# Cross-attention and a mixture of experts: tokens routed in two parts, the last stage by pairs of batches among the second part's tiles

### Which function is being tuned?

```python
x = x + cross_attention(layernorm(x), ctx)          # per batch: 128 queries, 128 keys
n = layernorm(x)
scores = sigmoid(n @ gate_w + gate_b)               # 16 experts
values, experts = top_k(scores, 2); values /= sum(values)
every = (silu(n @ wg[e]) * (n @ wu[e])) @ wd[e]     # only the two chosen are needed
x = x + n + mlp(n; shared weights) + values[0] * every[experts[0]] + values[1] * every[experts[1]]
```

### What was edited?

The 128 batches are routed in two parts, 104 and 24 batches, each with DRAM regions, counters, tables and tiles of its own: 208 + 16 = 224 tiles and 48 + 16 = 64 tiles, 288 in all. The first part's table is built by VectorE inside attention's steps (two small operations to a step), the expert weights are loaded there too, and the first ten tiles are issued among attention's last steps. The last stage takes pairs of batches; while tiles 230 to 292 are issued, 52 of the 64 pairs are issued among them, the other 12 follow. The shared expert's products are formed already transposed (weights stationary, 256 tokens streamed), so that no transpose of the hidden rows is left. The residual with the normalised token is one ScalarE operation in place of a VectorE sum. The gathers read their row numbers from the whole table, without a copy for each batch, into eight buffers of each kind in place of four. Tile stores go from ScalarE's queue to SyncE's. In the tile pipeline the down product comes four steps behind the load in place of three, several PSUM tiles are single in place of double, and ScalarE evicts the down product in place of VectorE.

```diff
-    REGION = TOKENS
-    TILES = TOP_K * TOKENS // P + E
+    PARTS = 2
+    SPLIT = 104
+    FIRST = (0, SPLIT)
+    COUNT = (SPLIT, BATCHES - SPLIT)
+    REGION = tuple(n * P for n in COUNT)
+    PART_TILES = tuple(TOP_K * n + E for n in COUNT)
+    TILES = sum(PART_TILES)
+    LAG = 4
+    PAIRS = BATCHES // 2
+    DRAIN = BATCHES + LEAD
+    EARLY = 10
+    LAST0 = PART_TILES[0] + LAG + 2
+
+    def for_attention(step, tile_step):
+        for i in range(DRAIN + EARLY // 2):
+            step(Batch(0, i, BATCHES, 8))
+            if i >= DRAIN:
+                for n in range(2 * (i - DRAIN), 2 * (i - DRAIN) + 2):
+                    tile_step(Batch(0, n, TILES, TURN))
+
+    def for_experts_and_last(tile_step, last_step):
+        taken = 0
+        for n in range(EARLY, TILES + LAG + 1):
+            tile_step(Batch(0, n, TILES, TURN))
+            due = max(0, n + 1 - LAST0) * (SPLIT // 2) // (TILES + LAG + 1 - LAST0)
+            for q in range(taken, due):
+                last_step(Batch(0, q, PAIRS, 4))
+            taken = due
+        for q in range(taken, PAIRS + 4):
+            last_step(Batch(0, q, PAIRS, 4))
...
 # GpSimd
-            rows_for_gather(Batch(0, 0, BATCHES, 4))
-            def last_step(i):
-                n = i.before(-1)
-                after(pool, S["gather_row_done"], i)
-                after(pool, S["part2_done"], i.before(4))
-                if n.exists():
-                    rows_for_gather(n)
+            def gather(i):
+                part = part_of(i)
+                if i.number in FIRST:
+                    pool.wait_ge(S["shift_done"], (part + 1) * (4 * E + 2))
+                    for n in range(4):
+                        pool.wait_ge(ye_out[n], (TILE0[part] + PART_TILES[part]) // 4 * 16)
+                after(pool, S["part2_done"], pair_of(i.before(8)))
                 for k, (dst, signal) in enumerate(((first, first_in), (second, second_in))):
...
+                    column = i.number * TOP_K + k
+                    g.indirect_dma_start(dst[i.slot8], None, ys_dram[part][:, :], bass.IndirectOffsetOnAxis(
+                        ap=out_row[:, column:column + 1], axis=0)).then_inc(signal[i.slot8], 16)
...
 # ScalarE, last stage
-                    a.activation(centred[i.slot][:], x1_back[i.slot4][:], ACT.Identity, bias=of_batch(i, 2)
-                                 ).then_inc(S["centred_done"], 1)
...
+                    for j in range(2):
+                        b = of_pair(i, j)
+                        m = a.activation(xn3[i.slot][:, j, :], x1_back[i.slot4][:, j, :], ACT.Identity,
+                                         bias=of_batch(b, 2), scale=of_batch(b, 3))
+                    m.then_inc(S["xn3_done"], 1)
+                    after(act, S["part_done"], i.before(4))
+                    for j in range(2):
+                        b = of_pair(i, j)
+                        m = a.activation(both[b.slot8][:], x1_back[i.slot4][:, j, :], ACT.Identity,
+                                         bias=of_batch(b, 2), scale=of_batch(b, 4))
+                    m.then_inc(S["both_done"], 1)
...
 # TensorE, last stage
-                    t_(pe_h[h.slot], hsh[h.slot][:], ident[:]).then_inc(S["hsh_turned"], 1)
...
-                    for c in range(DC):
-                        m = mm(pe_gu[t.slot], xn3_t[t.slot][:, c, :], gu_sb[:, c, :], c == 0, c == DC - 1)
+                    for n in range(2):
+                        for c in range(DC):
+                            m = mm(pe_gsh[:, n * 2 * P:(n + 1) * 2 * P], gu_sb[:, c, n * I:(n + 1) * I],
+                                   xn3_t[t.slot][:, c, :], c == 0, c == DC - 1)
                     m.then_inc(S["gsh_made"], 1)
```

More of the change, by code:

```diff
@@ L68, in quad_of, with pair_of, of_pair @@
     return Batch(batch.turn, batch.offset // 4, batch.batches // 4, batch.unroll // 4)
+def pair_of(batch):
+    return Batch(batch.turn, batch.offset // 2, batch.batches // 2, batch.unroll // 2)
+def of_pair(pair, j):
+    return Batch(pair.turn, 2 * pair.offset + j, 2 * pair.batches, 2 * pair.unroll)
 def after_first(engine, *events):
@@ L104, in xattn_moe_kernel @@
     HC = 4
-    REGION = TOKENS
-    TILES = TOP_K * TOKENS // P + E
-    TC = -(-TILES // P)
+    PARTS = 2
[4 more added lines that the diff above has]
+    PART_TILES = tuple(TOP_K * n + E for n in COUNT)
+    TILE0 = (0, PART_TILES[0])
+    TILES = sum(PART_TILES)
+    TC = tuple(-(-n // P) for n in PART_TILES)
     TURN = 8
-    TURNS = TILES // TURN + 1
+    TURN0 = (0, PART_TILES[0] // TURN)
+    TURNS = (PART_TILES[0] // TURN, PART_TILES[1] // TURN + 1)
+    assert all(n % TURN == 0 for n in PART_TILES) and SPLIT % 4 == 0
     assert E & (E - 1) == 0, "an expert's digit has whole bits"
-    DIGITS = (TURN + 2) // 2
+    LAG = 4
+    DIGITS = (TURN + LAG) // 2
     DIGIT_BITS = (E - 1).bit_length()
     FILLS = 4
-    LOADS = 6
-    TABLE_STEPS = 16
-    STAIR_STEPS = 4
+    TABLE_STEPS = 20
+    COLUMN_STEPS = 16
     QUAD = 4 * P
@@ L119, in xattn_moe_kernel, with part_of @@
     SLOTS = H // 2
-    xs_dram = nc.dram_tensor("expert_in", [E * REGION, D], fp32).ap()
-    ys_dram = nc.dram_tensor("expert_out", [TILES * P, D], fp32).ap()
+    PAIRS = BATCHES // 2
+    DRAIN = BATCHES + LEAD
+    EARLY = 10
+    LAST0 = PART_TILES[0] + LAG + 2
+    def part_of(batch):
+        return int(batch.number >= SPLIT)
+    def for_attention(step, tile_step):
[14 more added lines that the diff above has]
+            last_step(Batch(0, q, PAIRS, 4))
+    xs_dram = [nc.dram_tensor(f"expert_in{n}", [E * REGION[n], D], fp32).ap() for n in range(PARTS)]
+    ys_dram = [nc.dram_tensor(f"expert_out{n}", [PART_TILES[n] * P, D], fp32).ap() for n in range(PARTS)]
     x1_dram = nc.dram_tensor("after_attention", [TOKENS, D], fp32).ap()
@@ L164, in xattn_moe_kernel @@
         minus_half = sb("minus_half", [P, 1])
-        region_start = sb("region_start", [P, E])
+        region_start = sb("region_start", [P, PARTS, E])
         slot_all = sb("slot_all", [P, BATCHES, TOP_K])
         expert_all = sb("expert_all", [P, BATCHES, TOP_K])
-        kept = sb("kept", [P, BATCHES, 4])
+        kept = sb("kept", [P, BATCHES, 5])
         gate_all = kept[:, :, 0:TOP_K]
-        seen = sb("seen", [P, E], bf16)
+        seen = [sb(f"seen{n}", [P, E], bf16) for n in range(PARTS)]
         def two(name, shape, dt=fp32):
@@ L235, in xattn_moe_kernel @@
-        expert_row = sb("expert_row", [1, TURN * (TURNS + 2)])
-        row_tab = sb("row_tab", [1, TC * P], i32)
+        rows_of, tiles, tiles_end, final, full, back = (
+            two(name, [P, E]) for name in ("rows_of", "tiles", "tiles_end", "final", "full", "back"))
+        count_int, tiles_int = two("count_int", [P, E], i32), two("tiles_int", [P, E], i32)
+        edge, jump = two("edge", [P, 2, E + 1]), two("jump", [P, 2, E + 1])
+        out_shift = two("out_shift", [P, E + 1])
+        shift_part = [sb(f"shift_part{n}", [P, COUNT[n] * TOP_K]) for n in range(PARTS)]
@@ new lines, in xattn_moe_kernel @@
+        shifted = [sb(f"shifted{n}", [P, COUNT[n] * TOP_K]) for n in range(PARTS)]
+        ones_e = sb("ones_e", [P, E])
+        last_tile = two("last_tile", [P, 1])
+        tile_iota = [sb(f"tile_iota{n}", [P, TC[n]]) for n in range(PARTS)]
+        per_tile = [sb(f"per_tile{n}", [P, 3, TC[n], E]) for n in range(PARTS)]
+        sums = [sb(f"sums{n}", [P, 3, TC[n]]) for n in range(PARTS)]
+        table_col = [sb(f"table_col{n}", [P, 2, TC[n]]) for n in range(PARTS)]
+        turn_tab = sb("turn_tab", [1, 2 * sum(TURNS)], i32)
@@ L237, in xattn_moe_kernel @@
+        packed = [[sb(f"packed{g}_{n}", [1, TURNS[g], 2]) for n in range(2)] for g in range(PARTS)]
+        expert_row = sb("expert_row", [1, TURN * (sum(TURNS) + 2)])
+        row_tab = [sb(f"row_tab{n}", [1, TC[n] * P], i32) for n in range(PARTS)]
         zeros = sb("zeros", [P, D])
@@ L242, in carved @@
             return tiles if len(shape) == 2 else [a.rearrange("p (c t) -> p c t", c=shape[1]) for a in tiles]
-        xe, xe_t = carved(v_room, 0, 4), carved(v_room, 4 * D, 2, (P, DC, P))
-        te, ge, he, he_t = (carved(v_room, 6 * D + 2 * n * I, 2, (P, I)) for n in range(4))
-        tsh, gsh, hsh, hsh_t = (carved(v_room, 10 * D + 2 * n * I, 2, (P, I)) for n in range(4))
-        out_row = sb("out_row", [P, BATCHES * TOP_K], u32)
[L249 to L257, removed]
+        xe = x_sb
+        xe_t = [room[:, :, 2 * P:3 * P] for room in xn_t]
+        te, ge = ([room[:, n, 3 * P:3 * P + I] for room in xn_t] for n in range(2))
+        he, he_t = (carved(k_room[0], 2 * n * I, 2, (P, I)) for n in range(2))
+        ye = carved(k_room[0], 4 * I, 4)
+        tsh, gsh, hsh_t = (carved(v_room, 4 * n * I, 2, (P, 2 * I)) for n in range(3))
+        out_row = sb("out_row", [P, BATCHES * TOP_K], u32)
+        pair = (P, 2, D)
+        first, second = carved(q_room[0], 0, 8), carved(q_room[1], 0, 8)
+        xn3, part = carved(k_room[1], 0, 2, pair), carved(k_room[1], 4 * D, 2, pair)
```

(237 more changed lines are left out.)

353 lines of the change are left out of this document (132 added, 221 removed).

### What does the profiler show before the change?

How to read it: one execution, slowest core, us unless ns; L and a number is a source line. 1 busy time by engine, 2 the same in 40 slices (tenths; PEclk the granted TensorE clock), 3 DMA queues, 4 the chain that set the end, 5 groups by cost and what they waited for, 6 DMA issues and landing times.

```text
span 1944.7 us, 59892 instructions
## 1 busy us (share of the span) xinstructions
PE 1797.0 (92%) x17573; PEld 1279.3 (66%) x17573; DVE 1549.1 (80%) x6269; ACT 1031.5 (53%) x2593; POOL 918.8 (47%) x1507
## 2 busy tenths in 40 slices
PE   5999999999999999999999599999999988787776
PEld 3666666666666666666666477777777765454454
DVE  4899999999999999999998766666666657777777
ACT  2566666666666666666665233333333336566664
POOL 2355555555555555555554493000000008888887
PEclk8999999999999999999999799999999999999999
DMA  6766666666666666666665544444444446676666
GB/s 188 197 193 183 192 179 192 179 184 192 183 180 191 186 187 185 181 190 182 191 170 172 162 143 151 153 151 150 152 152 150 151 141 192 195 203 200 199 200 179
DMA packets 255198, 345.16 MB, mean 177 GB/s; under 512 B 36388, under 2 KB 222117, under 8 KB 246693
## 3 DMA queue, kind: packets, MB, share of 16 engines
q1 hardware_dynamic: 191140, 238.53, 42.4%
q0 software_dynamic: 24576, 67.14, 12.4%
q10 hardware_dynamic: 39168, 35.67, 5.3%
HBM read 194.40 MB, written 146.80 MB: 175 GB/s over the span
## 4 chain that ended last, share of the span: by engine, by line
PE 51%; issue 20%; POOL 17%; DMA 9%; DVE 2%; POOLq 0%; SPq 0%; ACT 0%; DVEq 0%; ACTq 0%
PE b L1036 24%; PE ps_s L1036 17%; DMA q_room<-expert_out,gather_row 6%; POOL q_room L561 6%; POOL expert_in L485 4%; PE ps_s L1205 3%; POOL mv L472 3%; POOL x_res L510 2%; PE b L1217 2%; PE b L1114 2%; POOL spare_pool L467 1%; PE b L1078 1%; DMA expert_out<-k_room 1%; POOL gather_row L547 1%; PE b L1100 1%
## 5 line engine op out<-in xcount | busy, mean ns | idle before, releaser
L472 POOL TENSOR_TENSOR mv<-ve,minus_half 128x1 f32<-128x1 f32 x256 | 142.7, 557 | 411.9 <-DVE ve L730 411.3
L760 DVE TENSOR_REDUCE neg_max<-ps_s 128x8 f32<-128x1024 f32 x256 | 300.3, 1216 | 5.3 <-PE ps_s L1036 5.3
L1036 PE MATMUL ps_s<-eg_sb,v_room 128*128 x1088 | 284.3, 384 | 1.9 <-DVE v_room L982 0.7
L583 ACT ACTIVATE probs<-ps_s 128x1024 f32<-128x1024 f32 x256 | 248.2, 1021 | 71.1 <-PE ps_s L1036 71.1
L485 POOL DMA_INDIRECT expert_in<-xn,slot_int x256 | 258.9, 1011 | 45.4 <-issue 45.3
L561 POOL DMA_INDIRECT q_room<-expert_out,gather_row x256 | 251.2, 981 | 59.3 <-issue 51.3
L547 POOL COPY gather_row<-out_row 128x2 uint32<-128x2 uint32 x128 | 29.3, 229 | 415.0 <-DMA expert_out<-k_room 414.4
L1036 PEld LDWEIGHTS ps_s<-eg_sb,v_room 128*128 128x128 f32 x1088 | 185.9, 191 | 24.6 <-issue 10.4
L571 ACT ACTIVATE v_room<-ps_s 128x256 f32<-128x256 f32 x272 | 104.5, 384 | 175.5 <-PE ps_s L1205 160.9
L975 DVE COPY v_room<-b 128x128 f32<-128x128 f32 x272 | 79.2, 291 | 137.2 <-PE b L1217 135.8
L1036 PE MATMUL b<-ed_sb,v_room 128*128 x544 | 163.7, 383 | 0.1
(11 more groups left out here) (166 smaller groups left out, 4136.0 us busy)
## 6 DMA issues: line engine op xcount, KB each, us to landing
v_room<-expert_in SPq DMA_DIRECT2D x272, 128.0 KB, 2.1
expert_out<-k_room ACTq DMA_DIRECT2D x272, 128.0 KB, 1.9
k_room<-halves SPq DMA_DIRECT2D x128, 256.0 KB, 4.0
q_room<-halves SPq DMA_DIRECT2D x128, 256.0 KB, 3.8
halves<-qk_hi SPq DMA_DIRECT2D x192, 128.0 KB, 2.1
x_sb<-in_x SPq DMA_DIRECT2D x128, 128.0 KB, 3.1
c_t<-in_ctx_t SPq DMA_DIRECT2D x32, 512.0 KB, 4.3
halves<-qk_lo SPq DMA_DIRECT2D x128, 128.0 KB, 2.1
```

The source lines that it names most:

```text
L472: g.tensor_tensor(target[b.slot][:, 2:3], source[b.slot][:], minus_half[:], ALU.pow).then_inc(done, 1)
L583: a.activation(probs[s.slot][:, pair:pair + 2, :, :], ps_s[:, pair:pair + 2, :].rearrange("p r (c t) -> p r c t", c=HC), ACT.Exp, scale=DH ...
L760: v.tensor_reduce(neg_max[s.slot][:, pair:pair + 2, :], ps_s[:, pair:pair + 2, :].rearrange("p r (c t) -> p r c t", c=HC), axis=AX.X, op=A ...
L1036: return t.matmul(dst, left, right, start=first, stop=last, skip_group_check=shared)
```

### How fast was the old version?

| | |
|---|---|
| median time | 1947.54 us |
| the profiled execution's own time | 1946.58 us |
| its span in the profile | 1944.7 us |
| TensorE busy | 1797.0 us, 92% of the span |
| VectorE busy | 1549.1 us, 80% |
| ScalarE busy | 1031.5 us, 53% |
| GpSimd busy | 918.8 us, 47% |
| granted TensorE clock, mean | 0.984 |
| moved by DMA | 345.16 MB, mean 177 GB/s |

### Faster or slower?

The kernel now needs 7.9% more time.

The changed kernel takes 2101.28 us (four runs, 2098.8 to 2105.65) against 1947.88 us: a ratio of 1.0787, interval 1.076 to 1.0814. It is 153 us slower, where 1845 us was forecast.

A forecast was written before the change was run, and what follows sets the result against it. TensorE was to bound the tiles, nearly every engine and DMA the mixed stretch: tiles to 1489 us, 52 pairs 281 to 1770, end to 1838, attention's extra operations 4, outside the span 2: 1845 us, range 1812 to 1888.

The forecast's parts named there:

- Up to the first pair: Attention's end and first tiles: tile 0 near 1095 us, tile 10 near 1112, 214 more at 1.76 us to 1489.
- The mixed stretch: 52 pairs beside the last 64 tiles: everything nearly full at once, 5.4 us a pair, 281 us, to 1770.
- The strongest way to the other side: Pairs among tiles: in-order streams do not overlap, 7.5 us a pair, 390 us, time 1954 us; chance of slower 0.04.
- The end: After the 52 pairs: last 48 gathers wait for the second part's stores, 58 us, landing and end 10: 1838.

### Why was the prediction wrong?

The main cause: in the stretch where pairs stand among tiles, each pair's residual rows are read from DRAM in the very step that uses them, by the SyncE stream, which by then is tied to TensorE's progress through the tiles. The read takes 4.5 us (median) and in most rounds nothing hides it: ScalarE waits for it 209.7 us in all. With that read issued two pairs earlier and nothing else changed, the kernel takes 1858.0 us in place of 2101.3; one pair earlier, 1861.4.

**Up to the first pair: nearly right.** The forecast had tile 0 at about 1095 us, tile 10 at about 1112 and the first 224 tiles done at 1489. TensorE takes up tile 0 at 1094, tile 10 at 1121 and tile 224 at 1497: the early tiles took longer than forecast (from 1094 to 1113 us TensorE worked 15.5 of 19 us, at a granted clock of 0.73), and from tile 10 on a tile takes the 1.76 us of the forecast. The first pair is issued eight tiles later than the forecast had it, so the mixed stretch begins at 1512 us, 23 us late. The table built inside attention costs nothing that shows: TensorE's work up to 1085 us is 1055.5 us, before the change 1056.6.

**The mixed stretch: the step that failed.** The forecast added up each engine's busy time for a pair and its 1.23 tiles (TensorE up to 5.8 us, GpSimd 4.8, VectorE 4.5, ScalarE 4.3, DMA 4.6) and took 5.4 us a pair, 281 us for 52, because everything would be nearly full. In that sum the wait for a pair's residual rows stood at nothing, since it never asked when each input is issued. Measured from 1512 us to the start of the last 48 gathers, the 52 pairs took 518 us, 10.0 us each. As a bound the sum was good: with the read two pairs ahead the same 52 pairs took 279 us, 5.4 us each, with TensorE 94% busy. That it fits to 2 us is in part luck, since eight of the 64 tiles that it counted in this stretch came before it. Before the change, the last stage's reads stood in a SyncE stage of their own, where a read waited only for its buffer, four batches back, and for results of earlier batches; the in-order interleaving put the wait for TensorE's transposes, a tile store and a result store before each of them, and closed the circle.

**Where the 239 us went.** Between the span as changed (2097 us) and with the read two pairs ahead (1858 us) lie 239 us, all behind 1512 us. From there to the end, TensorE's idle time falls from 202 to 42 us and its busy time from 383 to 304 us. So 160 us are idle time, and 79 us are the same products taking longer. That all of the 79 us come from the clock was not shown, but it fell: in one round of the changed kernel the four transposes of a pair take 1.12 us with the clock granted at 0.50, in another 0.66 us at 1.00, the two levels of 1.2 and 2.4 GHz. Over the mixed stretch the granted clock is 0.82 as changed, with an idle time of TensorE of 4.2 us on average in 42 waits for a pair's rows, and 0.98 with the read ahead. The Trainium skill, "TensorE: Matmul & The Clock Gate", section "HAM oscillation — how this bites in real kernels", describes a loop in which a DMA wait in every round sends the array back to its lower clock; this trace agrees, by the 0.82.

**The strongest way to the other side** was priced as no overlap at all, 7.5 us a pair and 1954 us. The real outcome went past it. A run with all pairs behind the tiles, that is with no overlap, took 1946.0 us, as long as the kernel before; here the closed circle is worse than the serial order. In it TensorE does the work of tiles and pairs one after the other and waits for the normalised rows on top, 177 us in all; with the pairs in a stage of their own that wait is 8.6 us.

**The end: right.** For the last 48 gathers and the landing 68 us were forecast; from the start of these gathers to the end of the span it is 67 us, as changed and with the read ahead alike.

**Not the causes.** Two parts with their 16 more tiles, the early tiles and the paired last stage together change next to nothing without the interleaving: with all pairs behind the tiles the time is 0.9979 of the time before. DMA bandwidth does not bind either: the changed kernel's stretch moves 128 GB/s, and the faster one 249 GB/s.

### What carries over to other kernels?

When two stages are woven into one in-order stream, go through the DMA queue's stream too: note for each transfer what its issuing engine has waited for just before, and how many steps lie between its issue and its use. A sum of busy times bounds the mixed stage from below; it is its time only if each load is issued at least its landing time ahead of its use ("Issue the DMA early, do compute, wait on its semaphore late" says the Trainium skill, "DMA: Bandwidth & Descriptors", section "Rules for kernel authors"; here one step ahead, in one run, was worth 240 us). In a profile the sign is a stretch in which every engine and the DMA are well below full and the chain passes through one transfer again and again.

### What did the runs show of the hardware that was not expected?

A read of half the bytes, 128 KB in place of 256 KB, landed only 0.7 us earlier (3.8 against 4.5 us), although tile loads of 128 KB in the same stretch land in 2.3 us. What holds it was not tried. And with twice the traffic, 249 GB/s in place of 128, a read of 256 KB took 4.9 us in place of 4.5, while tile loads went from 2.3 to 3.0 us. So this read became no shorter, and yet the kernel took 243 us less with it issued two pairs earlier: what it cost was settled by where it was issued.
